# Graph network on one core: adjacency ring by destination, windows of 12, one-hots in batches of 8 tiles

**Profile.** One profiled execution on the slowest core, in us unless ns is written; L12 is line 12 of the kernel. 1 busy time (PEld: TensorE's weight loads), 2 busy tenths in 40 slices (PEclk: granted clock), 3 DMA queues, 4 the chain that ended last, 5 costly groups with the idle time before them and its releaser, 6 DMA issues.

```text
span 3777.8 us, 70561 instructions
## 1 busy us (share of the span) xinstructions
PE 2548.1 (67%) x11640; PEld 1819.4 (48%) x11641; DVE 1971.6 (52%) x7062; ACT 1480.0 (39%) x4192; POOL 2295.0 (61%) x2379
## 2 busy tenths in 40 slices
PE   1888888888888975555555555554666665665678
PEld 0666666666666444444343344443444444444444
DVE  7666666666666244554444455544344444444433
ACT  2555555555555135455455554553011111111111
POOL 4676666667664027666566665653777777777720
PEclk9999999999999977776676766676556656666579
DMA  3788888888899849777678877776222222222234
GB/s 111 93 103 95 100 97 97 98 96 103 112 126 120 282 118 78 70 67 66 65 69 70 70 69 69 68 64 77 69 53 52 53 52 52 52 53 52 53 92 122
DMA packets 456799, 322.07 MB, mean 85 GB/s; under 512 B 362294, under 2 KB 398400, under 8 KB 456512
## 3 DMA queue, kind: packets, MB, share of 16 engines
q1 hardware_dynamic: 381376, 166.34, 37.8%
q0 software_dynamic: 75264, 154.29, 24.1%
HBM read 223.75 MB, written 96.72 MB: 85 GB/s over the span
## 4 chain that ended last, share of the span: by engine, by line
DMA 26%; PE 25%; issue 21%; POOL 15%; DVE 6%; ACT 2%; DVEq 2%; ACTq 2%; POOLq 0%; SPq 0%; PEldq 0%
DMA work<-node_table,stage 26%; POOL work L496 15%; PE bank L856 7%; PE bank L877 7%; PE bank L984 6%; PE bank L912 3%; DVE agg L1249 1%; DVEq L615 1%; ACTq L615 1%; ACT agg L626 1%; DVE agg L575 1%; PE bank L908 1%; PE bank L883 1%; ACT stage L647 0%; DVE work L1169 0%
## 5 line engine op out<-in xcount | busy, mean ns | idle before, releaser
L496 POOL DMA_INDIRECT work<-node_table,stage x2352 | 2282.0, 970 | 1294.1 <-issue 813.8
L856 PE MATMUL bank<-work 128*128 128x140 f32 (+1 forms) x4704 | 1213.3, 386 | 1006.5 <-DMA work<-node_table,stage 408.5
L856 PEld LDWEIGHTS bank<-work 128*128 128x128 f32 x4704 | 882.9, 253 | 1237.5 <-issue 564.9
L877 PE MATMUL bank<-agg 128*128 128x350 f32 (+1 forms) x2352 | 849.0, 475 | 0.0
L639 ACT ACTIVATE agg<-bank 128x350 f32 x784 | 371.3, 474 | 820.1 <-PE bank L883 810.0
L1196 DVE TENSOR_TENSOR agg<-agg,bank 128x140 f32 (+1 forms) x1176 | 340.9, 290 | 617.1 <-PE bank L856 488.4
L1169 DVE TENSOR_SCALAR work<-iota,key 128x140 f32<-128x140 f32 x1580 | 403.7, 297 | 391.0 <-issue 263.7
L626 ACT ACTIVATE agg<-iota,agg 128x128 f32<-128x128 f32 x1580 | 540.8, 391 | 161.4 <-issue 124.2
L877 PEld LDWEIGHTS bank<-agg 128*128 128x128 f32 (+1 forms) x2352 | 379.7, 175 | 124.8 <-issue 11.9
L631 ACT ACTIVATE agg<-agg,cols 128x256 f32<-128x256 f32 (+1 forms) x790 | 401.2, 508 | 29.6
L647 ACT ACTIVATE stage<-src 128x4 int32 (+1 forms) x588 | 115.9, 197 | 742.3 <-PE bank L856 742.3
(11 more groups left out here) (147 smaller groups left out, 1309.8 us busy)
## 6 DMA issues: line engine op xcount, KB each, us to landing
adjacency_weights<-agg SPq DMA_DIRECT2D x49, 1200.0 KB
agg<-adjacency_weights SPq DMA_DIRECT2D x30, 1280.0 KB, 6.8
work<-node_table,stage POOLq DMA_INDIRECT x2352
adjacency_counts<-agg SPq DMA_DIRECT2D x49, 600.0 KB
agg<-adjacency_counts SPq DMA_DIRECT2D x30, 640.0 KB, 4.2
agg<-in_logits SPq DMA_DIRECT2D x1, 3920.0 KB, 15.1
node_table<-work SPq DMA_DIRECT2D x48, 64.0 KB
out<-x SPq DMA_DIRECT2D x24, 64.0 KB
```

The source lines that it names most:

```text
L496: return pool.indirect_dma_start(dst, None, table, bass.IndirectOffsetOnAxis(ap=index, axis=0))
L856: last = pe.matmul(ps[:, 0:n], msg[:, s, :], oh[:, s % (OHRING * GT), 0:n], start=(j == 0), stop=(j == GT - 1))
L877: last = pe.matmul(pa, lo_ohs[ai][:, s, :], a_ohs[ai][:, s, :], start=(j == 0), stop=(j == GT - 1 and carry is None))
```

**Timings so far.**

| | us |
|---|---|
| median of three runs | 3642.67 |
| lowest and highest run | 3627.54 and 3647.12 |
| span of the profiled execution | 3777.8 |
| PE busy in the span | 2548.1 (67%) |
| POOL busy | 2295.0 (61%) |
| DVE busy | 1971.6 (52%) |
| ACT busy | 1480.0 (39%) |

**Reference program.**

```python
def _layernorm(x, axis=-1, eps=1e-05):
    m = jnp.mean(x, axis=axis, keepdims=True)
    v = jnp.var(x, axis=axis, keepdims=True)
    return (x - m) / jnp.sqrt(v + eps)
...
# layer 0: 8 relations, weighted edges
W = jnp.einsum('rb,bio->rio', w_comp, bases)
msg = x[edge_src] * edge_norm[:, None]
agg = jax.ops.segment_sum(msg, edge_type * N + edge_dst, num_segments=R * N).reshape(R, N, -1)
out = jnp.einsum('rni,rio->no', agg, W)
...
# layer 1: weighted mean of the neighbours
agg = jax.ops.segment_sum(x[src] * edge_weight[:, None], dst, num_segments=num_nodes)
agg = agg / jnp.maximum(deg, 1.0)[:, None]
return x + alpha * (agg @ W.T + b)
...
# layer 2, twice: 10 relations, the type is the argmax of ten logits of the edge
edge_type = jnp.argmax(msg[:, NODE_EMB_DIM:-NODE_EMB_DIM], axis=1)
sums = segment_sum(x[src], dst * 10 + edge_type); cnt = segment_sum(ones, dst * 10 + edge_type)
mean = (sums / jnp.maximum(cnt, 1.0)[:, None]).reshape(N, 10, -1)
return jnp.einsum('nrd,rdo->no', mean, w_rel) + x @ root + bias
...
# layer 3: plain mean of the neighbours
out = mean @ W_rel.T + b_rel + x @ W_root.T
out / jnp.maximum(norm, 1e-12)
...
h = relu(layernorm(x)); x = x + layer(h)      # around each of the four layers
```

**Patch.** The adjacency windows go into a ring of four blocks by destination, and each block of 128 columns is stored once, where before each ring of 8 groups stored 96 columns. The first column of a window, which it shares with the window before, is added by VectorE (the join); the carry matmul is gone. A window spans 12 destinations instead of 14. One-hots for messages and counts are made for 8 tiles by one group of VectorE instructions. The edge types are worked out 34 tiles at a time inside pass 0, so pass 0 counts degrees and pass 2 counts by type. ScalarE takes blocks out of the ring in all gather passes. The first two of the five pieces of the first dense chunk are loaded early, and the other three lie where the adjacency ring was.

```diff
-WIN = 14
+WIN = 12
...
-PE_LOADS = {0: 4, 2: 8}
+BATCH_GROUPS = 4
 PASSES = 5
-FIN = 16
-TAKEN_BY_ACT = [3]
+FIN = 24
+TAKEN_BY_ACT = [0, 2, 3]
...
+EARLY_PIECES = 2
+TYPED = 34
...
-COUNTS = [0]
+COUNTS = [0, 2]
...
-        def sp_flush_ring(sp, k, r, parity):
+        def sp_flush_block(sp, k, b):
...
-            base = sp.value_load(base_row[0:1, bass.ds(RING * r, 1)], min_val=0, max_val=N - 1)
-            sp.wait_ge(placed, RING * r + (BANKS + ai * NG + RING))
+            sp.wait_ge(folded, b + (ai * NB + 1))
             sp.sem_inc(sp_go, 1)
-            sp.wait_ge(flushed, 16 * r + 16 * ai * ITER)
-            sp.sem_inc(sp_go, 1)
-            sp.dma_start(adj[ai][:, :, bass.ds(base, CAP)],
-                         abufs[ai][:, :, parity, :]).then_inc(flushed, 16)
+            sp.dma_start(adj[ai][:, :, bass.ds(b * P, P)],
+                         abufs[ai][:, :, bass.ds(ring_place(b), P)]).then_inc(flushed, 16)
...
+        def sp_load_logits(sp, j, n):
+            sp.dma_start(few_logits[:, 0:n, :], logit_in[:, bass.ds(j * TYPED, n), :]).then_inc(few_loaded, 16)
...
-                sp_flush_ring(sp, k, 2 * j + 3, 1)
+                sp_flush_block(sp, k, j)
+                if k == 0:
+                    sp_load_logits(sp, j, TYPED)
                 if k == 2:
                     sp_store_block(sp, k, j)
-                sp_flush_ring(sp, k, 2 * j + 4, 0)
...
+            early = EARLY_PIECES if k == 0 and EARLY_CHUNK else 0
...
+            for b in range(NB - 2, NB):
+                sp_flush_block(sp, k, b)
...
+            sp.wait_ge(flushed, 16 * NB)
+            sp.wait_ge(cleared, NB + 1)
+            sp_load_chunk(sp, 1, 0, True, range(EARLY_PIECES if EARLY_CHUNK else 0, PIECES))
...
-                        pool.wait_ge(flushed, 16 * ITER)
-                        pool.memset(abuf_w[:, 0:NB * CAP], 0.0).then_inc(pool_prep, 1)
+                        pool.wait_ge(piece_used, NC * PIECES)
+                        pool.memset(abufs[1], 0.0).then_inc(pool_prep, 1)
+                        pool.memset(ring[:, R0 + 1:, :], 0.0).then_inc(pool_prep, 1)
...
-        def act_place(act, k, g, u, parity, place):
+        def act_place(act, k, g, u, place):
             ai = BUILDS[k]
             act.wait_ge(adj_done, g + (OHRING + ai * NG + 1))
             act.sem_inc(act_go, 1)
-            act.activation(abufs[ai][:, :, parity, bass.ds(place, WIN)],
-                           bank[2 + u % BANKS][:, 0:NB * WIN].rearrange("p (b n) -> p b n", n=WIN),
+            act.activation(abufs[ai][:, :, bass.ds(place + 1, WIN - 1)],
+                           bank[2 + u % BANKS][:, 0:NB * WIN].rearrange("p (b n) -> p b n", n=WIN)[:, :, 1:],
                            ACT.Copy).then_inc(placed, 1)
...
+                        if b is not None and first_turn + u == 4:
+                            act.wait_ge(folded, b + (BUILDS[k] * NB + 1))
+                            act.wait_ge(cleared, b + (BUILDS[k] * NB + 1))
+                        act_place(act, k, g + u, u, places[u])
...
+            if u % BATCH_GROUPS == 0:
+                pe.wait_ge(oh_ready, batch + (gi * BATCHES + 1))
...
             if k in COUNTS:
                 for j in range(GT):
-                    s = u * GT + j
-                    v = s % (HALF * GT)
-                    last = pe.matmul(ps[0:R2, n:n + WIN], t_oh[:, u // HALF, v, :],
-                                     n_oh[:, u // HALF, v, :], start=(j == 0), stop=(j == GT - 1))
+                    h, v = divmod(u * GT + j, tiles4)
+                    one, at = (ones10[:, :], eqd[:, h, v, :]) if k == 0 else (t_oh[:, h, v, :], n_oh[:, h, v, :])
+                    last = pe.matmul(ps[0:R2, n:n + WIN], one, at, start=(j == 0), stop=(j == GT - 1))
...
+            pe.wait_ge(joined, g + (ai * NG + 1))
             for j in range(GT):
                 s = (u * GT + j) % (OHRING * GT)
-                last = pe.matmul(pa, lo_ohs[ai][:, s, :], a_ohs[ai][:, s, :],
-                                 start=(j == 0), stop=(j == GT - 1 and carry is None))
-            if carry is not None:
-                before = parity if u % RING else 1 - parity
-                pe.wait_ge(placed, g + (ai * NG + BANKS))
-                last = pe.matmul(pa.rearrange("p (b n) -> p b n", n=WIN)[:, :, 0:1],
-                                 ident_h[:, :] if ai else ident[:, :],
-                                 abufs[ai][:, :, before, bass.ds(carry, 1)], start=False, stop=True)
+                last = pe.matmul(pa, lo_ohs[ai][:, s, :], a_ohs[ai][:, s, :], start=(j == 0), stop=(j == GT - 1))
...
+        def dve_onehots(dve, k, g, h, batch):
+            gi, n = GATHER[k], RELS[k] * WIN
+            tiles = bass.ds(GT * g, tiles4)
+            o = oh[:, h * tiles4:(h + 1) * tiles4, 0:n]
+            dve.wait_ge(seg_done, g + (gi * NG + BATCH_GROUPS))
+            if k == 0:
+                if not isinstance(batch, int) or batch:
+                    dve.wait_ge(oh_ready, batch)
+                dve.tensor_tensor(eqd[:, h, :, :], iota_ps[:, 0:WIN].unsqueeze(1).broadcast_to([P, tiles4, WIN]),
+                                  local[:, tiles].unsqueeze(2).broadcast_to([P, tiles4, WIN]),
+                                  ALU.is_equal).then_inc(oh_part, 1)
+                dve.tensor_tensor(eqr_ps, iota_ps[:, 0:R0].unsqueeze(1).broadcast_to([P, tiles4, R0]),
+                                  key[:, tiles].unsqueeze(2).broadcast_to([P, tiles4, R0]),
+                                  ALU.is_equal).then_inc(oh_part, 1)
+                dve.wait_ge(oh_part, 3 * batch + 1)
+                dve.tensor_tensor(eqdw, eqd[:, h, :, :], weight[:, tiles].unsqueeze(2).broadcast_to([P, tiles4, WIN]),
+                                  ALU.mult).then_inc(oh_part, 1)
+                dve.wait_ge(oh_part, 3 * batch + 3)
+                dve.tensor_tensor(o.rearrange("p t (r d) -> p t r d", d=WIN),
+                                  eqr_ps.unsqueeze(3).broadcast_to([P, tiles4, R0, WIN]),
+                                  eqdw.unsqueeze(2).broadcast_to([P, tiles4, R0, WIN]),
+                                  ALU.mult).then_inc(oh_ready, 1)
+                return
+            if k in COUNTS:
+                dve.tensor_tensor(n_oh[:, h, :, :], iota_ps[:, 0:WIN].unsqueeze(1).broadcast_to([P, tiles4, WIN]),
+                                  local[:, tiles].unsqueeze(2).broadcast_to([P, tiles4, WIN]), ALU.is_equal)
+                dve.tensor_tensor(t_oh[:, h, :, :], iota_ps[:, 0:R2].unsqueeze(1).broadcast_to([P, tiles4, R2]),
+                                  type10[:, tiles].unsqueeze(2).broadcast_to([P, tiles4, R2]), ALU.is_equal)
+            dve.tensor_tensor(o, iota_ps[:, 0:n].unsqueeze(1).broadcast_to([P, tiles4, n]),
+                              key[:, tiles].unsqueeze(2).broadcast_to([P, tiles4, n]),
+                              ALU.is_equal).then_inc(oh_ready, 1)
...
+        def dve_join(dve, k, g, u, place):
+            ai = BUILDS[k]
+            dve.wait_ge(placed, g + (ai * NG + BANKS + 1))
+            dve.wait_ge(joined, g + (ai * NG + BANKS))
+            one = abufs[ai][:, :, bass.ds(place, 1)]
+            dve.tensor_tensor(one, one, bank[2 + u % BANKS][:, 0:NB * WIN].rearrange(
+                "p (b n) -> p b n", n=WIN)[:, :, 0:1], ALU.add).then_inc(joined, 1)
...
+        def dve_fold_adjacency(dve, k, b):
+            ai, q = BUILDS[k], b + k * NB
+            groups = min(BODY * b + HEAD + 4, NG) if isinstance(b, int) else BODY * b + (HEAD + 4)
+            head = abufs[ai][:, :, bass.ds(ring_place(b), WIN)]
+            tail = abufs[ai][:, :, RB:RB + WIN]
+            dve.wait_ge(placed, groups + (ai * NG + BANKS))
+            dve.wait_ge(joined, groups + (ai * NG + BANKS))
+            step_on(dve, q, dve.scalar_tensor_tensor(head, tail, first_slot[:, bass.ds(b, 1)], head,
+                                                     ALU.mult, ALU.add))
+            dve.tensor_scalar(tail, tail, other_slot[:, bass.ds(b, 1)], None, ALU.mult).then_inc(folded, 1)
+        def dve_clear_adjacency(dve, k, b):
+            ai = BUILDS[k]
+            dve.wait_ge(flushed, b * 16 + 16 * (ai * NB + 1))
+            dve.sem_inc(dve_go, 1)
+            dve.tensor_copy(abufs[ai][:, :, bass.ds(ring_place(b), WIN)],
+                            zero.unsqueeze(2).broadcast_to([P, NB, WIN])).then_inc(cleared, 1)
+        def dve_types(dve, b, n):
+            q = b
+            dve.wait_ge(few_loaded, b * 16 + 16)
+            some = type10[:, bass.ds(b * TYPED, n)]
+            logit, eq10, top10 = few_logits[:, 0:n, :], few_eq[:, 0:n, :], few_top[:, 0:n]
+            step_on(dve, q, dve.tensor_reduce(top10, logit, X, ALU.max))
+            step_on(dve, q, dve.tensor_tensor(eq10, logit, top10.unsqueeze(2).broadcast_to([P, n, R2]), ALU.is_equal))
+            step_on(dve, q, dve.tensor_tensor(eq10, eq10, down[:, :].unsqueeze(1).broadcast_to([P, n, R2]), ALU.mult))
```

(122 more changed lines are left out.)

118 lines of the change are left out of this document (55 added, 63 removed).

**Predicted.** It took pass 0 as bound by TensorE, pass 2 by no engine, and pass 3 by the gathers' pace. 80 + 50 + 30 - 25 is 135 us less, so 3508 us, 8 in 10 between 3370 and 3640.

**Outcome.** The kernel now needs 1.3% more time.

| | before, us | after, us |
|---|---|---|
| median (4 runs each, the comparison predicted) | 3635.11 | 3682.18 |
| lowest to highest | 3625.11 to 3647.12 | 3679.14 to 3684.69 |
| ratio, 95% interval | | 1.0134, 1.0095 to 1.0172 |
| the same two kernels on a later occasion (chip 1), medians of 7 and 4 runs | 3783.25 | 3681.15 |
| ratio there, 95% interval | | 0.9731, 0.9695 to 0.9766 |

The changed kernel took 1.3% longer. Its own time was nearly the same on two occasions, 3682 and 3681 us, but that of the kernel before moved (3635, 3719 and 3783 us on three, the last two on chips 8 and 1), so the sign of the comparison hangs on the occasion.

A forecast was written before the change was run, and what follows sets the result against it.

The forecast's parts named there:

- Pass 0, 80 us less: Pass 0: TensorE drops about half a microsecond a group, gathers take over at 2.65 to 2.7 us; about 80 us less.
- The way to a slower kernel: Both building passes: each join makes VectorE wait for ScalarE's copy, 0.4 us more on 784 groups, about 3780 us; slower 0.13.
- Columns of the adjacency product: Pass 0, TensorE: the adjacency product falls from 1.52 us a group to about 1.30 at 300 columns instead of 350.
- Pass 2, 50 us less: Pass 2: ScalarE does the take and TensorE no longer waits for ScalarE's copy of the group before; 50 us less.
- Preparation, 30 us less: Preparation: four VectorE sweeps over 7,840 logits leave it, over 20 us, and with the load of the logits 30 us.
- The boundaries, 25 us more: Around the passes: late loads of three first dense chunk pieces, and ring clearing waiting for the dense pass; some 25 us.

**Why the prediction was wrong.**

The prediction was 3508 us, 135 less than before, as the sum of four terms; measured was 3682.18 us against 3635.11. The main cause is the join, VectorE's addition of the column that two windows share, which replaced the carry matmul: without it the changed kernel took 3460.93 us (one run), so it costs 220 us for 180 us of VectorE's own work. That is more than the 174 us by which the changed kernel without it undercuts 3635 us. Stretches of the kernel before are taken below from a second profile of it, of 3703.8 us, unless said otherwise.

- **Pass 0, 80 us less: the step that failed.** The prediction took the half microsecond of work that TensorE was to lose per group for the pass's gain, with the gathers as the next limit at 2.65 to 2.7 us a group. Without the join the pass runs at just that, 2.66 us; with it at 2.99, against 2.75 in the kernel before. Between 400 and 1000 us TensorE's work fell by 0.16 us a group only, from 536.38/218 to 461.76/201 us, and its idle time rose by 0.40, from 0.29 to 0.69 us. The step counted the busy time that left TensorE and not the waits that came in. Before, ScalarE's copy freed an adjacency bank (of PSUM, the memory that TensorE's products are written to). Now the bank goes from the product to ScalarE's copy, then to VectorE's join, then back to TensorE, and VectorE's queue, which also frees the message banks, stands still for 0.63 us a group (127.2 us for 201 joins) until ScalarE has copied. TensorE has two banks of each kind and can lead by two groups only. The timeline shows what follows, from 710 to 716 us: VectorE stands 2.82 us before a join, loading places into registers, and TensorE's next product waits 0.94 us for that join; then VectorE makes one-hots, and TensorE waits 1.27 us for the addition that frees a message bank.
- **How it costs.** With the join adding a constant column, so that it no longer waited for ScalarE's copy of its window, the kernel took 3538.94 us: 142 of the 220 us are that wait. The other 78 are left of the join's work and its place in VectorE's queue; how they come about stays open, since TensorE waited only 3.2 us in 600 of pass 0 for that join. With the join moved behind the building of one-hots the kernel took 3695.57 us: VectorE waited 100 us less for ScalarE's copy in 600 us and was busy no longer, and TensorE waited longer for the bank, 125.8 us against 45.1.
- **The scale of the 80 us.** They were read off the profile of 3777.8 us, with pass 0 at 2.89 us a group, and taken off a median of 3642.67. Even without the join pass 0 was 93 us shorter than in that profile, but only 46 shorter than in the second one.
- **The way to a slower kernel.** The prediction named it, lockstep of the two building passes, at 0.4 us a group, and gave a slower kernel 13%. Measured it is 220/784 = 0.28 us a group. (The 3780 us that it named don't follow from its own figures: 3508 + 0.4 x 784 is 3822.) The mechanism was right; the chance was far too low for something that every group does, and the likeliest case held none of it.
- **Columns of the adjacency product.** 1.52 us a group was to fall to 1.30 with 300 columns instead of 350. It measured 341.0/234 = 1.46. TensorE's granted clock in pass 0, 400 to 1000 us, as a share of full speed, was 0.97 in the kernel before and 0.89 after: TensorE idled 64 us of the 600 before and 138 after, and part of its time was granted the lower of its two levels, 1.2 instead of 2.4 GHz. A mean instruction took 492 ns against 498, so the smaller product saved almost nothing. By columns and mean clock alone it would be 498 x 300/350 x 0.97/0.89 = 465 ns, an estimate; the other 27 ns aren't explained.
- **Pass 2, 50 us less.** It became 89 us shorter, and without the join it is 188 shorter. That handing the take, the copy of a block out of the ring, to ScalarE might move VectorE's stall rather than remove it came true in part: 8.2 to 8.6 us before each take are gone, and a gap of about 5 us once a block stands before a join, where other gaps, for the loads of places, are of 2.0 us. In 600 us TensorE's wait for ScalarE's copy in front of the carry, 7.2 us, gave way to 38.2 for the join. TensorE's waits for gathered rows are no longer among the large ones, and the DMA share fell from 0.77 to 0.26; which part brought how much wasn't taken apart.
- **Preparation, 30 us less.** 33 us, from 86.4 to 53.1 us until the first copy of a window.
- **The boundaries, 25 us more.** 20 us: from the last copy of a window in pass 0 to the first in pass 2 it was 174.8 us and is 195.3, with the join or without.
- **Which time of before.** The three runs behind the 3642.67 us spread by 0.5%, and two other occasions, on chips 8 and 1, gave 3719 and 3783 us. On the last the changed kernel is 2.7% faster. Between two profiles of the kernel before, 3777.8 and 3703.8 us, the whole difference lies in the passes with a DMA share of 0.77 and more, and TensorE's idle time until gathered rows landed fell with the span, from 408.5 to 363.9 us. That the DMA engines set the rest of the spread is inferred: there is no profile of it at 3635 us.

**What to carry to other kernels.**

Before a step is moved from a busy engine to an idle one, draw the loop of each buffer: who fills it, who frees it, and through whose queues that goes. A matmul that added one column cost 0.32 us on the bound engine; the same addition on an engine with room put a second engine in series before every bank was free, and cost 0.28 us a group. Filling the idle time in front of such a step gained nothing here (14 us more), since what comes behind it was awaited; taking away the wait for ScalarE's copy gave 142 us. More buffers in the loop are the other way out; that wasn't tried.

**What the runs showed of the hardware.**

- A register load of eight words took 0.55 us where the words began at a multiple of eight, and 1.74 us or more one word further; of four words from a multiple of four it took 0.34 us, of five 0.59 us (medians). With the eight words aligned again, and the five loaded as one and four, the kernel took 24 us less.
- The DMA cost of the stores. The rows of the hardware queue in pass 0, 400 to 1000 us (packets, MB, share of 16 engines), of the kernel before, profiled again, and of the changed one; then of the changed one in pass 2, 1600 to 2200 us:

```profile
q1 hardware_dynamic: 88187, 34.76, 57.5%
```

```profile
q1 hardware_dynamic: 43680, 23.56, 13.7%
```

```profile
q1 hardware_dynamic: 43680, 11.50, 8.1%
```

A packet, nearly all of 384 bytes, occupied an engine for 0.575 x 16 x 600 / 88187 us = 63 ns on average; after, with most of 512 bytes, 30 ns, and in pass 2, with most of 256 bytes, 18 ns. The Trainium skill, "DMA: Bandwidth & Descriptors", section "Specifications", gives 512 bytes as the least transfer for line rate, with a read-modify-write below that. The changed kernel agrees, by a sixth: its packets of 256 bytes moved 11.50 MB in 0.081 x 16 x 600 us, 14.8 bytes per ns, those of 512 bytes 17.9. The 63 ns are another matter: in the trace of the kernel before half of the packets of 384 bytes took 25 ns or less, but one in ten took 121 ns or more. What made these long isn't shown. The DMA engines lost two thirds of their load in pass 0, a share of 0.85 against 0.30; how much of the pass that load had cost wasn't taken apart, since without the join the pass became 46 us shorter with the carry gone as well.
